# Feed forward's first tiles: first bias in four transfers, one copy moved ahead of the first Gelu, buffers cleared two tiles later

## Chip, cores and metric

One Trainium2 chip, 8 cores. Each core runs the same program on data of its own and exchanges nothing with the others. The metric is the device time of the slowest core in microseconds, the median of several executions. The kernel before took 1098.07 us (three executions, 1096.59 to 1098.36).

## What is computed

A decoder of two layers on x of 2 x 2048 rows of 512 values. Each layer is attention, cross attention on a context of 77 rows, and feed forward, each on a layernorm of x and added to x. The change is in the feed forward of layer 0:

```
def act_quant(x):
    scale = 127.0 / jnp.clip(jnp.max(jnp.abs(x), axis=-1, keepdims=True), 1e-05)
    q = jnp.clip(jnp.round(x * scale), -128.0, 127.0) / scale
...
def bitlinear(x, w, b):
    xq = act_quant(rmsnorm(x))
    wq = weight_quant(w)
    return jnp.einsum('bsd,fd->bsf', xq, wq) + b
h = bitlinear(x, w1, b1)
h = jax.nn.gelu(h, approximate=False)
return bitlinear(h, w2, b2)
```

Rows are scaled and rounded to integers, the weights are ternary, and each product is scaled back as it leaves PSUM. The attention that follows, in layer 1, runs over segments of 64 rows with a memory that is carried from one to the next.

## The kernel before, in words

Cores 0 to 3 take one batch, cores 4 to 7 the other. All 2048 rows of the batch are worked through by each of its four cores up to the attention of layer 1, since that has a state that runs along the rows; after it each core works on its own quarter. The program is a row of phases with a barrier of all engines between them. The feed forward phase `l0_ffn` (L835) begins at about 386 us of the span and ends at about 561.

The work of a phase is cut into 16 tiles of 128 rows. Each engine has a list of stages with lags, and `run_stages` issues, in iteration i, each stage in the list's order for tile i minus its lag. So the order of an engine's instructions is that of the list, and a stage that waits holds all behind it. Two buffers alternate by tile (the index p).

What one tile goes through, with its line:

- TensorE turns the tile's integers (`turn_x`, L1108); for tiles 0 to 7 they stand ready from the phase before. ScalarE copies the turned integers from PSUM (`keep_qxT`, L1063, tile f_qxT).
- TensorE does 16 up matmuls of 512 columns, four into each of four banks (`up`, L1127). VectorE scales each bank and adds the first bias, 512 columns each (`bias`, L1012): four additions for a tile, the first of which needs the bias in SBUF.
- ScalarE applies Gelu to all 2048 columns (`gelu`, L1075) and squares them with a sum (`square`, L1090); VectorE takes the largest value (`top_h`, L1019); GpSimd makes the root of the mean square (`h_root`, L912 to L916); VectorE makes the scale (`bound_h`, `inverse_h`, `scale_h`, L1027 to L1041).
- ScalarE scales (`scale_h`, L1095), GpSimd rounds (`round_h`, L923), TensorE turns (`turn_h`, L1117), ScalarE copies (`keep_qhT`, L1070), TensorE does 16 down matmuls (`down`, L1137), VectorE adds the result to x (`residual`, L1048).

In between, GpSimd adds the second bias to x (`add_b2`, L906), splits the weights of the next attention in two parts (`split_weights`, L929 and L931), and, in the stage `clear`, clears buffers of the next attention: at tile 0 the memory, the vd buffer and the causal mask (L936 to L942), at tile 8 two more (L947 to L951). Nothing in this phase reads them.

ScalarE's list is

```
run_stages(act, [(3, scale_h), (2, gelu), (1, late(integers_of_x)), (2, square), (1, keep_qxT), (3, keep_qhT)])
```

so that in iteration 2 it issues Gelu 0, square 0, and then the copy of tile 1's turned integers. TensorE's list is up (lag 2), down (4), turn_x (1), turn_h (3): in iteration 3 it begins with the up matmuls of tile 1, which need that copy. VectorE's list has scale_h (lag 3) ahead of bias (lag 2), so it makes tile 0's scale before it adds the biases of tile 1. GpSimd's list ends with clear (lag 2), behind split_weights, and begins with round_h (lag 3).

SP's queue, at the start of the phase, issues the first bias (128 x 2048, 1 MB, L881), the second bias (128 x 512, 256 KB, L882), the four weights of the next attention (L884, 1 MB each), and two small inputs. Both biases count on one semaphore, `b_in`. It is waited for by VectorE before its first bias addition and by GpSimd before its first `add_b2`, each for 32, so for both transfers.

Of the kernel before, what the change touches and what calls it, by code (L numbers as in the profile page):

```python
# [17 lines left out]
D = 512  # L18
# [18 lines left out]
def run_stages(eng, stages, n=TB):  # L37

    for i in range(n + max(lag for lag, _ in stages)):
        for lag, stage in stages:  # L40
            if 0 <= i - lag < n:
                stage(i - lag, (i - lag) % 2)


def reached(eng, sem, t, k=1, per=1):

    eng.wait_ge(sem, t * per + k)


def freed(eng, sem, t, k=1, per=1, back=2, n=TB):  # L50

    t = min(t - back, n - 1)
    if t >= 0:
        eng.wait_ge(sem, t * per + k)
# [780 lines left out]
def l0_ffn(nc, d, x, ffn, inf, attn_in, ident, identb, ones, minus_half, eps, consts):  # L835


    with ExitStack() as ctx:
        ph = Phase(nc, ctx, "f0")
        b1 = ph.sb("b1", [P, F])  # L840
        b2 = ph.sb("b2", [P, D])
        w_unit = ffn.unit
        ps = ph.banks()
        b_in = ph.sem("b_in")
        xn = ph.sb("xn", [P, 2, D])
        qx = ph.sb("qx", [P, 2, D], BF16)
        qxT = ph.sb("qxT", [P, 2, DC, P], BF16)
# [27 lines left out]
        def late(stage):  # L875

            return lambda t, p: stage(t - EARLY, p) if t >= EARLY else None

        @block.sync
        def _(sp):  # L880
            sp.dma_start(b1[:], d["b_f0_1"]).then_inc(b_in, 16)  # L881
            sp.dma_start(b2[:], d["b_f0_2"]).then_inc(b_in, 16)  # L882
            for n, name in enumerate("qkvo"):
                sp.dma_start(inf.raw[:, n], d[f"w_a1{name}"]).then_inc(attn_in[n], 16)  # L884
            sp.dma_start(inf.beta[:], d["beta"]).then_inc(inf.loaded, 16)
            sp.dma_start(inf.mine[:], d["mine"]).then_inc(inf.loaded, 16)

        @block.gpsimd
        def _(pool):
# [10 lines left out]
            def add_b2(t, p):  # L900

                if t == 0:
                    pool.wait_ge(b_in, 32)
                if t >= EARLY:
                    reached(pool, xn_ready, t - EARLY)
                tt(x[:, t], x[:, t], b2[:], ALU.add).then_inc(b2_added, 1)  # L906
# [25 lines left out]

            def clear(t, p):

                if t == 0:
                    nc.gpsimd.memset(inf.memory[:], 0.0)  # L936
                    nc.gpsimd.memset(inf.vd[:], 1.0)
                    nc.gpsimd.memset(inf.causal[:], 0.0).then_inc(causal_made, 1)
                    for s in range(2):
                        pool.wait_ge(causal_made, 1 + s)  # L940
                        half = inf.causal[s * SEG:(s + 1) * SEG]
                        nc.gpsimd.affine_select(out=half, in_=half, compare_op=ALU.is_ge, fill=NEG, base=0,  # L942
                                                pattern=[[-1, SEG]], channel_multiplier=1).then_inc(causal_made, 1)
                    pool.wait_ge(causal_made, 3)
                if t == 2 * DC:
                    pool.wait_ge(wl_made, 2 * DC)
                    nc.gpsimd.memset(inf.kdiag_flat, 0.0)  # L947
                    nc.gpsimd.memset(inf.vpair_flat, 0.0).then_inc(causal_made, 1)
                    for n in range(2):
                        pool.wait_ge(causal_made, 4 + n)  # L950
                        nc.gpsimd.memset(inf.vpair[n * SEG:(n + 1) * SEG, :, :, :, n, DK], 1.0).then_inc(causal_made, 1)  # L951
                    pool.wait_ge(causal_made, 6)

            run_stages(pool, [(3, round_h), (0, late(x_roots)), (2, h_root), (2, add_b2), (2, split_weights), (2, clear)])

        @block.vector
        def _(dve):
# [46 lines left out]
            def bias(t, p):  # L1004

                freed(dve, qh_ready, t)
                if t == 0:
                    dve.wait_ge(b_in, 32)
                for n in range(4):
                    reached(dve, h_psum, t, n + 1, 4)  # L1010
                    cols = slice(n * D, (n + 1) * D)
                    nc.vector.scalar_tensor_tensor(out=hid[:, p, cols], in0=psH(n), scalar=ffn.scale[:, t:t + 1],  # L1012
                                                   in1=b1[:, cols], op0=ALU.mult, op1=ALU.add).then_inc(h_biased, 1)
# [30 lines left out]
            def residual(t, p):  # L1044
# [5 lines left out]


            run_stages(dve, [(1, late(normalise)), (1, late(top_x)), (3, bound_h), (3, inverse_h), (3, scale_h), (2, bias),
                             (0, late(statistics)), (1, late(bound_x)), (0, late(mean_and_variance)), (1, late(quantise)),
                             (2, top_h),
# [3 lines left out]
        def _(act):  # L1058
# [35 lines left out]
                reached(act, kh_ready, t)  # L1094
                nc.scalar.activation(hid[:, p], hid[:, p], ACT.Copy, scale=ah[:, p, 3:4], bias=ROUND).then_inc(h_rounded, 1)  # L1095

            run_stages(act, [(3, scale_h), (2, gelu), (1, late(integers_of_x)), (2, square), (1, keep_qxT), (3, keep_qhT)])

        @block.tensor
        def _(pe):  # L1100
# [1663 lines left out]
```

## Time and profile before

| | |
|---|---|
| median of three executions | 1098.07 us |
| the execution that was profiled | 1097.0 us |
| its span on the slowest core (core 3) | 1095.2 us |
| spans of the eight cores | 1086.3 to 1095.2 us |
| TensorE matmul busy, core 3 | 967.0 us (88%) |
| VectorE | 762.1 us (70%) |
| ScalarE | 648.2 us (59%) |
| GpSimd | 364.4 us (33%) |

The profile is of one execution. Times are in us from the first instruction of the core that is shown, core 3 where no other is named. In a timeline a row is a run of like instructions: start, time that they take together, engine, line, operation, output and input, how many; in brackets the idle time of the engine before it and what ended it. PE is TensorE, DVE is VectorE, ACT is ScalarE, POOL is GpSimd, SP is SyncE.

### The profile page before, as it was taken

Reading aid. Unit: us, or ns where it says so; the run is one execution under the profiler, and the core shown is the slowest. Engines: PE = TensorE matmul, PEld = TensorE weight load, DVE = VectorE, ACT = ScalarE, POOL = GpSimd, SP = SyncE. Lnnn points to the kernel's source line nnn. Section 1 sums busy time; section 2 is a strip of 40 time slices with the busy share of each in tenths; the row PEclk is TensorE's granted clock in tenths of the full one; section 3 lists DMA queues with packets and bytes.
Section 4 is the critical chain, followed back from the end, with each engine's and each line's share of the span. In section 5 each row is a group of like instructions: output and inputs, shape, how many; then the busy total and the mean of one; then the engine's idle time right before and its main releaser. Section 6 shows DMA issues by size and latency. Waiting matters only on the chain. (4 is left out here: it accounts for less than half of the span.)

```text
span 1095.2 us, 25271 instructions; the slowest of 8 cores (1086.3 to 1095.2 us)
## 1 busy us (share of the span) xinstructions
PE 967.0 (88%) x9835; PEld 651.4 (59%) x9835; DVE 762.1 (70%) x1565; ACT 648.2 (59%) x1422; POOL 364.4 (33%) x636
## 2 busy tenths in 40 slices
PE   4999985899999848988869999999999995998996
PEld 1454444666666414444447778777777663577885
DVE  4435426999898636799837888888888874556553
ACT  3334372676777538888947657666666532327663
POOL 2333433222343126788730122322222233232000
PEclk9999997999999879999989999999999995899999
DMA  8400800000000060000020000100000001514550
GB/s 274 155 2 20 288 1 1 2 2 1 2 2 3 1 202 1 1 1 1 1 84 2 2 2 3 40 2 3 2 2 2 2 2 34 185 40 154 193 157 37
DMA packets 13455, 52.25 MB, mean 48 GB/s; under 512 B 2635, under 2 KB 2891, under 8 KB 10008
## 3 DMA queue, kind: packets, MB, share of 16 engines
q1 hardware_dynamic: 12904, 47.49, 13.1%
q10 hardware_dynamic: 432, 3.15, 0.9%
q8 instruction: 79, 1.29, 0.5%
q14 instruction: 40, 0.33, 0.1%
HBM read 49.58 MB, written 1.05 MB: 46 GB/s over the span
## 5 line engine op out<-in xcount | busy, mean ns | idle before, releaser
L665 ACT ACTIVATE x_probs<-x_banks,x_ntop 128x77 f32<-128x77 f32 x256 | 79.1, 336 | 28.0 <-DVE x_ntop L547 28.0
L1127 PE MATMUL f_banks<-store_first,f_qxT 128*128 128x512 bf16 x128 | 41.9, 411 | 24.2 <-ACT f_qxT L1063 24.2
L1137 PE MATMUL f_banks<-store_store,f_qhT 128*128 128x512 bf16 x256 | 57.9, 379 | 2.3 <-DVE all_x L1048 1.5
L2277 DVE TENSOR_TENSOR store_store<-store_store 128x1024 bf16<-128x1024 f32 x30 | 37.2, 1241 | 28.1 <-ACT store_store L2355 28.0
L1012 DVE SCALAR_TENSOR_TENSOR f_hid<-f_banks,store_scale,f_b 128x512 f32<-128x512 f32 x64 | 45.3, 745 | 15.9 <-DMA f_b<-in_b_f 11.2
L665 ACT ACTIVATION_READ_ACCUMULATOR x_probs<-x_banks,x_ntop 128x1 f32 x256 | 55.3, 216 | 0.0
L1872 PE MATMUL a_banks<-a_xh,store_wh 128*128 128x128 bf16 x512 | 50.5, 222 | 3.2 <-ACT a_v L1706 1.8
L2607 PE MATMUL l_banks<-all_x,store_store 128*128 128x256 bf16 x384 | 48.2, 276 | 4.2 <-DVE all_x L2333 3.2
L1872 PE MATMUL a_banks<-a_xl,store_wh 128*128 128x128 bf16 x512 | 50.3, 222 | 0.0
L1872 PE MATMUL a_banks<-a_xh,store_wl 128*128 128x128 bf16 x512 | 50.2, 221 | 0.0
L356 PE MATMUL a_banks<-a_wh,a_xl 128*128 128x512 bf16 x192 | 50.2, 384 | 0.0
L356 PE MATMUL a_banks<-a_wh,a_xh 128*128 128x512 bf16 x192 | 50.2, 384 | 0.0
L356 PE MATMUL a_banks<-a_wl,a_xh 128*128 128x512 bf16 x192 | 49.7, 382 | 0.0
L1019 DVE TENSOR_REDUCE f_ah<-f_hid 128x1 f32<-128x2048 f32 x16 | 36.6, 2285 | 15.9 <-ACT f_hid L1075 15.4
L768 PE MATMUL x_banks<-all_ident,x_probs 128*77 128x128 f32 x256 | 38.3, 283 | 10.0 <-DVE x_probs L558 10.0
L685 ACT COPY x_pT<-x_banks 77x512 f32<-77x512 f32 x64 | 35.2, 591 | 19.7 <-PE x_banks L768 19.7
L1075 ACT ACTIVATE f_hid<-f_hid 128x2048 f32<-128x2048 f32 x16 | 30.6, 1910 | 25.1 <-DVE f_hid L1012 25.1
L1137 PEld LDWEIGHTS f_banks<-store_store,f_qhT 128*128 128x128 bf16 x256 | 24.9, 98 | 32.3 <-DVE all_x L1048 1.6
L2607 PEld LDWEIGHTS l_banks<-all_x,store_store 128*128 128x128 bf16 x384 | 37.6, 99 | 10.0 <-DVE all_x L2333 4.0
L494 POOL TENSOR_TENSOR x_var_eps<-x_mv,all_eps 128x1 f32<-128x1 f32 x16 | 3.0, 189 | 117.4 <-DVE x_mv L525 117.4
L236 DVE TENSOR_SCALAR l_q_hat<-a_banks,a_rnorm 128x512 f32<-128x512 f32 x16 | 12.0, 751 | 42.9 <-POOL a_rnorm L207 42.9
L1559 DVE TENSOR_TENSOR store_memory<-a_banks,store_memory 32x132 f32<-32x132 f32 x128 | 36.8, 288 | 6.7 <-PE a_banks L1852 3.6
(419 smaller groups left out, 2906.2 us busy)
## 6 DMA issues: line engine op xcount, KB each, us to landing
store_store<-in_w_f SPq DMA_DIRECT2D x32, 512.0 KB, 3.5
store_store<-in_w_f SPq DMA_DIRECT2D x8, 1024.0 KB, 16.4
all_x<-in_x SPq DMA_DIRECT2D x16, 256.0 KB, 3.2
store_store<-in_w_x SPq DMA_DIRECT2D x4, 1024.0 KB, 10.2
store_store<-in_w_a ACTq DMA_DIRECT2D x3, 1024.0 KB, 11.0
store_store<-in_w_x0q SPq DMA_DIRECT2D x1, 1024.0 KB, 8.3
store_store<-in_w_x0k SPq DMA_DIRECT2D x1, 1024.0 KB, 11.3
store_store<-in_w_x0v SPq DMA_DIRECT2D x1, 1024.0 KB, 13.5
```

Of the source, the lines that this page charges most:

```text
L356: mm = nc.tensor.matmul(bank, s[:, p, c, :], half[:, j, c, :], start=n + c == 0, stop=n == 2 and c == DC - 1)
L665: e = nc.scalar.activation(probs[:, p, h], psS(j)[:, n], ACT.Exp, bias=ntop[:, p, h:h + 1], accum_out=total[:, p, h:h + 1])
L685: nc.scalar.copy(pT[:, g % 2].rearrange("k n t -> k (n t)"), psP(g)).then_inc(pT_ready, 1)
L768: mm = nc.tensor.transpose(psP(g)[:, n * P:(n + 1) * P], probs[:, p, g * HC + n, :], ident[:])
L1012: nc.vector.scalar_tensor_tensor(out=hid[:, p, cols], in0=psH(n), scalar=ffn.scale[:, t:t + 1], in1=b1[:, cols], op0=ALU.mult, op1=ALU.add ...
L1019: nc.vector.tensor_reduce(ah[:, p, 0:1], hid[:, p], AX_X, ALU.max, apply_absolute_value=True).then_inc(toph_ready, 1)
L1127: mm = nc.tensor.matmul(psH(n), qxT[:, p, c, :], ffn.up(c)[:, n * D:(n + 1) * D], start=c == 0, stop=c == DC - 1)
L1137: mm = nc.tensor.matmul(psY, qhT[:, p, c, :], ffn.down(c), start=c == 0, stop=c == FC - 1)
L1559: nc.vector.tensor_tensor(block, psM[r, :, g], block, ALU.add).then_inc(m_ready, 1)
L1872: mm = nc.tensor.matmul(bank[:, j * P:(j + 1) * P], w[:, weight, c, j * P:(j + 1) * P], s[:, p, c, :], start=n + c == 0, stop=n == 2 and c ...
L2277: nc.vector.tensor_tensor(wl[:, r].rearrange("p w c t -> p (w c t)"), raw[:, r], wh[:, r].rearrange("p w c t -> p (w c t)"), ALU.subtract) ...
L2607: mm = nc.tensor.matmul(psE(j), w[:, r, 1, j], s[:, g % 2], start=f == 0 and n == 0, stop=f == FC - 1 and n == 2, skip_group_check=True)
```

## The change

The first bias comes in four transfers of 512 columns, each with a semaphore of its own, and VectorE waits for quarter n before the n-th addition of tile 0. The second bias alone counts on `b_in`, and GpSimd waits for 16 there. In ScalarE's list the copy of turned integers stands in front of Gelu for tile 1, and where it was for all other tiles. The clearing of tile 0 is done at tiles 2 (the memory and vd) and 3 (the causal mask).

```diff
@@ -842,6 +842,7 @@
         w_unit = ffn.unit
         ps = ph.banks()
         b_in = ph.sem("b_in")
+        b1_in = [ph.sem(f"b1_in{n}") for n in range(4)]
         xn = ph.sb("xn", [P, 2, D])
         qx = ph.sb("qx", [P, 2, D], BF16)
         qxT = ph.sb("qxT", [P, 2, DC, P], BF16)
@@ -878,7 +879,9 @@
 
         @block.sync
         def _(sp):
-            sp.dma_start(b1[:], d["b_f0_1"]).then_inc(b_in, 16)
+            for n in range(4):
+                cols = slice(n * D, (n + 1) * D)
+                sp.dma_start(b1[:, cols], d["b_f0_1"][:, cols]).then_inc(b1_in[n], 16)
             sp.dma_start(b2[:], d["b_f0_2"]).then_inc(b_in, 16)
             for n, name in enumerate("qkvo"):
                 sp.dma_start(inf.raw[:, n], d[f"w_a1{name}"]).then_inc(attn_in[n], 16)
@@ -900,7 +903,7 @@
             def add_b2(t, p):
 
                 if t == 0:
-                    pool.wait_ge(b_in, 32)
+                    pool.wait_ge(b_in, 16)
                 if t >= EARLY:
                     reached(pool, xn_ready, t - EARLY)
                 tt(x[:, t], x[:, t], b2[:], ALU.add).then_inc(b2_added, 1)
@@ -932,9 +935,10 @@
 
             def clear(t, p):
 
-                if t == 0:
+                if t == 2:
                     nc.gpsimd.memset(inf.memory[:], 0.0)
                     nc.gpsimd.memset(inf.vd[:], 1.0)
+                if t == 3:
                     nc.gpsimd.memset(inf.causal[:], 0.0).then_inc(causal_made, 1)
                     for s in range(2):
                         pool.wait_ge(causal_made, 1 + s)
@@ -1004,9 +1008,9 @@
             def bias(t, p):
 
                 freed(dve, qh_ready, t)
-                if t == 0:
-                    dve.wait_ge(b_in, 32)
                 for n in range(4):
+                    if t == 0:
+                        dve.wait_ge(b1_in[n], 16)
                     reached(dve, h_psum, t, n + 1, 4)
                     cols = slice(n * D, (n + 1) * D)
                     nc.vector.scalar_tensor_tensor(out=hid[:, p, cols], in0=psH(n), scalar=ffn.scale[:, t:t + 1],
@@ -1094,7 +1098,16 @@
                 reached(act, kh_ready, t)
                 nc.scalar.activation(hid[:, p], hid[:, p], ACT.Copy, scale=ah[:, p, 3:4], bias=ROUND).then_inc(h_rounded, 1)
 
-            run_stages(act, [(3, scale_h), (2, gelu), (1, late(integers_of_x)), (2, square), (1, keep_qxT), (3, keep_qhT)])
+            def second(stage):
+
+                return lambda t, p: stage(t, p) if t == 1 else None
+
+            def others(stage):
+
+                return lambda t, p: stage(t, p) if t != 1 else None
+
+            run_stages(act, [(3, scale_h), (1, second(keep_qxT)), (2, gelu), (1, late(integers_of_x)), (2, square),
+                             (1, others(keep_qxT)), (3, keep_qhT)])
 
         @block.tensor
         def _(pe):
```

## Rows read from the trace of the kernel before

**Rows 1.** The cores: span and mean granted TensorE clock.

```profile
core 0: 1089.9 us, clock 0.956
...
core 3: 1095.2 us, clock 0.954
...
die 0 (median of its cores): 1091.3 us, clock 0.955
die 1 (median of its cores): 1088.2 us, clock 0.961
```

**Rows 2.** Page, costliest groups: count, busy us, mean ns, idle before and its end.

```profile
L1012 DVE SCALAR_TENSOR_TENSOR f_hid<-f_banks,store_scale,f_b 128x512 f32<-128x512 f32 x64 | 45.3, 745 | 15.9 <-DMA f_b<-in_b_f 11.2
```

**Rows 3.** Timeline of VectorE, core 3.

```profile
396.36 2.73 DVE L1012 SCALAR_TENSOR_TENSOR f_hid<-f_banks,store_scale,f_b 128x512 f32<-128x512 f32 x4 [11.22 <-DMA f_b<-in_b_f]
...
404.85 0.21 DVE L1041 TENSOR_SCALAR f_ah<-f_ah,f_rh 128x1 f32<-128x1 f32 x1
405.51 0.75 DVE L1012 SCALAR_TENSOR_TENSOR f_hid<-f_banks,store_scale,f_b 128x512 f32<-128x512 f32 x1 [0.45 <-PE f_banks L1127]
...
426.60 3.10 DVE L1012 SCALAR_TENSOR_TENSOR f_hid<-f_banks,store_scale,f_b 128x512 f32<-128x512 f32 x4
```

**Rows 4.** Timeline of ScalarE, core 3.

```profile
386.97 0.59 ACT L1063 COPY f_qxT<-f_banks 128x512 bf16<-128x512 bf16 x1 [2.33 <-PE f_banks L1108]
...
399.12 1.91 ACT L1075 ACTIVATE f_hid<-f_hid 128x2048 f32<-128x2048 f32 x1 [10.26 <-DVE f_hid L1012]
...
410.20 1.91 ACT L1075 ACTIVATE f_hid<-f_hid 128x2048 f32<-128x2048 f32 x1 [3.10 <-DVE f_hid L1012]
...
420.81 1.91 ACT L1075 ACTIVATE f_hid<-f_hid 128x2048 f32<-128x2048 f32 x1 [2.46 <-DVE f_hid L1012]
```

**Rows 5.** Timeline of TensorE's matmuls, core 3.

```profile
387.61 1.03 PE L1127 MATMUL f_banks<-store_first,f_qxT 128*128 128x512 bf16 x2 [0.68 <-ACT f_qxT L1063]
...
392.27 0.59 PE L1127 MATMUL f_banks<-store_store,f_qxT 128*128 128x512 bf16 x2
392.70 0.39 PE L1108 MATMUL f_banks<-all_identb,all_own 128*128 128x128 bf16 x4
403.59 1.03 PE L1127 MATMUL f_banks<-store_first,f_qxT 128*128 128x512 bf16 x2 [10.50 <-ACT f_qxT L1063]
...
432.43 1.06 PE L1117 MATMUL f_banks<-all_identb,f_qh 128*128 128x128 bf16 x16
```

**Rows 6.** SP's first issue; then transfers issued between 380 and 440, us to landing.

```profile
386.50 0.33 SPq L881 DMA_DIRECT2D f_b<-in_b_f  x1
...
f_b<-in_b_f SPq DMA_DIRECT2D x1, 1024.0 KB, 6.6
store_store<-in_w_a1q SPq DMA_DIRECT2D x1, 1024.0 KB, 11.3
...
f_b<-in_b_f SPq DMA_DIRECT2D x1, 256.0 KB, 9.5
```

**Rows 7.** Timeline of GpSimd, core 3.

```profile
404.26 1.26 POOL L906 TENSOR_TENSOR all_x<-all_x,f_b 128x512 f32<-128x512 f32 x1
...
407.26 0.54 POOL L936 MEMSET store_memory<- 128x528 f32 x1
407.74 0.98 POOL L937 MEMSET store_vd<- 128x1056 f32 x1
...
408.95 0.61 POOL L942 TENSOR_SCALAR_AFFINE_SELECT store_causal<-store_causal 64x64 f32<-64x64 f32 x2
...
429.26 1.90 POOL L923 TENSOR_SCALAR f_qh<-f_hid 128x2048 bf16<-128x2048 f32 x1
```

**Rows 8.** Stretches of core 3: busy by engine, granted clock (PEclk), DMA share, GB/s.

```profile
392.00:393.50 1.50, 1.09 (x9) 0.50 (x6) 0.00 (x0) 0.00 (x0) 0.00 (x0) 1.00 1.25 280
...
398.00:400.00 2.00, 0.00 (x0) 0.00 (x0) 1.08 (x2) 0.88 (x1) 0.00 (x0) 0.50 1.09 307
```

**Rows 9.** Timeline of ScalarE, core 0.

```profile
393.56 1.91 ACT L1075 ACTIVATE f_hid<-f_hid 128x2048 f32<-128x2048 f32 x1 [5.81 <-DVE f_hid L1012]
...
405.10 1.91 ACT L1075 ACTIVATE f_hid<-f_hid 128x2048 f32<-128x2048 f32 x1 [3.54 <-DVE f_hid L1012]
```

## The prediction

> **What bounds it now.** I first read the cores [rows 1]. All eight run the same program; core 3 ends last at 1095.2 us, core 0 at 1089.9. The run that was profiled took 1097.0 us, so 1.8 us lie around core 3's span, and it is 1.1 us under the median of 1098.07 against which I forecast. A measurement of this kernel can tell about 0.2%, some 2.2 us, from no change.
>
> Next the costliest groups by line [rows 2]: in feed forward the bias addition on VectorE (L1012) lost 11.2 us to the transfer of the biases in one single wait. The timelines of the four engines show it at the start of the phase. Tile 0's integers are turned and copied at 386.97 [rows 4]; its 16 up matmuls run from 387.61 to about 392.27 + 0.59 = 392.9 [rows 5]; yet the four bias additions begin only at 396.36 [rows 3]. ScalarE idles 10.26 us until the first Gelu at 399.12 [rows 4]. TensorE has the turned integers of tile 1 ready at 392.70 + 0.39 = 393.1, but their copy stands behind Gelu and square in ScalarE's order, so its up matmuls begin only at 403.59, after 10.50 us of idleness [rows 5]. VectorE is done with tile 0's scale at 404.85 + 0.21 = 405.06 and then takes tile 1's biases one at a time as the banks fill [rows 3]; Gelu 1 begins at 410.20 [rows 4]. No other work fills these holes on any engine: a first Gelu that is earlier moves everything behind it. The phase after the fill is a rigid chain from one Gelu to the next.
>
> **The change part by part, on core 3.**
>
> 1. First bias in four transfers, awaited one by one, and the second bias no longer awaited by VectorE. SP issues three more transfers. One issue takes 0.33 us [rows 6], so the second bias and all that follow start 1 to 1.4 us later (the upper end is three spacings from the first issue to the second). The first bias (1 MB) landed 6.6 us after 386.50, at 393.1; the second (256 KB) 9.5 us after its own issue, at about 396.4 [rows 6]. VectorE waited for that one. Now it needs quarter n for tile n of the banks. The last quarter is the end of the same megabyte: I take the same 393.1, plus 0.2 us for 2 KB rows in place of 8 KB ones, an estimate; its bounds are below, with the first rival. Bias addition 3 then runs 393.3 to 394.05 (one takes 0.75 us [rows 3]), and Gelu 0 starts at about 394.1: **5.0 us** earlier than 399.12. The floor is that of TensorE: matmuls end at 392.9, one addition, 393.65. Quarters 0 to 2 land before the last, and their banks fill one after another between 387.61 and 392.9, so their additions are out of the way by then, except perhaps one (0.75 us, kept for the range).
>
> 2. The copy of tile 1 ahead of Gelu 0. It costs 0.59 us of ScalarE [rows 4], and waits for the turn on TensorE, which ends at 393.1. So ScalarE is free at about 393.75, before the biases are done on core 3: it costs nothing there. Where the transfer is fast, the copy itself is the floor: Gelu 0 at 393.8 in core 3's terms. Behind this wait stand only Gelu 0 and square 0, which have no data before 393.65. What it brings: tile 1's up matmuls start near 393.8, while the clock is still granted in full (1.00, the 2.4 GHz level, in the stretch to 393.5; it had fallen to 0.50, 1.2 GHz, by 398 after TensorE had stood still since 393.1 [rows 8]). Even at tile 0's pace (387.61 to 392.9, half of it at the lower level) they end at 399.1. VectorE reaches tile 1's additions only after tile 0's scale, near 400, so all four banks are full by then and the four run back to back in 3.10 us, as they do at 426.60 [rows 3]. From Gelu 0 to Gelu 1: 404.85 − 399.12 = 5.73 to the last scale instruction, its 0.21, and 3.10 for the four: 9.0 us, against 410.20 − 399.12 = 11.08 now [rows 3, 4]. That is **2.1 us** more. The gain is not the 10.50 us of TensorE's wait: the chain through Gelu, square, root and scale stays, and only the trickle of banks behind it goes.
>
> 3. The clearing moved from tile 0 to tiles 2 and 3 on GpSimd. Removed in front of tile 0's rounding: 0.54 + 0.98 us of memsets, then a small memset and two selections of 0.61 in all, some 2.5 us with their waits, from 407.26 on [rows 7]. All this is 5.0 us earlier now, so the rounding of tile 0 can start near 402.3, right behind the weight split, and ends by 404.2. ScalarE wants its turned integers only behind Gelu 1 (from 403.1), a square as long (1.91 each, an estimate for the square) and a copy of 0.59, at 407.5: covered by 3 us. Left at tile 0, the clearing would have made that 0.8, about as much as the turn itself takes (16 transposes, from 432.43, in 1.06 us [rows 5]). Added at tile 2: 1.52 us in front of its rounding, which ran 429.26 to 431.16 [rows 7]; its turn on TensorE began at 432.43 [rows 5]. So 1.27 us are covered and at most 0.25 us come through, against ScalarE's copies, which begin later still. Tile 3 gets the rest, about 1 us, covered by the same 1.27. I take **0** for both, up to 0.25 lost. Nothing in this phase reads the cleared buffers. If the cover were gone, 1.5 and 1 us would come back, 2.5 in all.
>
> 4. GpSimd adds the second bias from 404.26 [rows 7], now 5.0 earlier, 399.3; it lands by 396.4 plus 1.4, covered. The weights for q are issued within 1 us of the first bias and land 11.3 us after that, by 398.7 [rows 6], plus up to 1.4: GpSimd wants them behind that addition (1.26 us), at 400.5. Covered.
>
> Sum for core 3: 5.0 + 2.1 = **7.1 us**, span 1088.1. Is another core then the last? Core 0's Gelu 0 came after only 5.81 us of idleness [rows 9], not 10.26; with the copy as its floor it starts 0.9 us earlier (core 3's 393.8 is 4.94 us behind the same point), and Gelu 1 follows in 9.0 instead of 405.10 − 393.56 = 11.54: 3.4 us in all, span 1086.5. Core 3 still ends last, by 1.6 us. So the profiled execution would give 1089.9, and the median 1091.0, **7.1 us less (0.65%)**.
>
> **A rule against the change.** The trace: 1 MB and the 256 KB behind it landed 3.3 us apart on core 3 [rows 6]; a fixed cost for each transfer, one after another, cannot be excluded by that row. The Trainium skill, "DMA: Bandwidth & Descriptors", sections "Anatomy of one DMA" and "Measured (HBM→SBUF ...)", puts about 2.0 us plus bytes over 436 GB/s on each transfer (taken on GpSimd's path) and advises batches of 1 MiB or more. By the page, as an estimate, four quarters strictly in turn would take 10.4 us instead of 4.4, and the change would bring about 3 us in place of 7.
>
> **Rivals.**
>
> A. *The quarters land late* (18%). The last quarter lands where the second bias did, at 396.4, the latest row at hand [rows 6]: one slow engine or small rows in a contended memory. Addition 3 ends at 397.15, Gelu 0 at 397.2, gain 1.9 + 2.1 = 4.0: 1094.1. For it: the 3.3 us lag above. Against it: most of the lag is behind the megabyte, and quarters are within it. The other bound is the floor of TensorE and the copy, 393.8: gain 7.4.
>
> B. *Another core is the last, or core 3 was unlucky in the profile only* (10%). The gain of core 0 is 3.4 us. If in most runs the last core had waited as little as core 0, the time would be 1098.1 − 3.4 = 1094.7. For it: waits differ much from core to core. Against it: a core becomes the last because its biases come late; die 0 ends 3.1 us behind die 1 at medians [rows 1].
>
> C. *The clock* (6%, of it 2% slower than before). TensorE's long hole (393.1 to 403.59) moves behind tile 1's matmuls, to about 398 to 404, and each later stretch meets the clock's changes at another moment. Die 0 at 0.955 ends 3.1 us behind die 1 at 0.961 [rows 1]: 5 us for 0.01. If core 3's mean clock fell by 0.014, from 0.954 to 0.940, all the gain would be gone; at 0.935 the time is 1098.1 − 7.1 + 9.5 = 1100.5, slower. Against it: the hole gets shorter, not longer, and all that is moved lies in some 30 us of the span. The same clock may also help: Gelu 2 came 10.61 us after Gelu 1 [rows 4], where 9.0 would do; up to 1.6 us are to be had if tile 2's matmuls meet the full clock.
>
> **The numbers.** Forecast as summed 66%: 1091.0, itself from 1089.4 (7.1 + 1.6) to 1092.2 (one bias addition and 0.25 lost). A 18%, B 10%, C 6%. The range for 8 in 10 takes in A and B at their values: 1089.2 to 1094.9. Faster by over 0.2%: 66 + 18 + 8 of B = 0.92; within 0.2%: 0.06; slower: 0.02.
>
> **What would show it.** On the core that ends last: the first bias addition waits for TensorE or for a quarter at 389 to 391, not until 396; Gelu 0 is 7.1 us behind tile 0's copy (now 12.15); the copy of tile 1 stands ahead of Gelu 0; Gelu 1 follows Gelu 0 in 9.0 us, with the additions of tile 1 in one unbroken row; the memsets appear at tiles 2 and 3, with the turn of tile 2 no later against its Gelu than before. I am wrong if the last quarter lands past 394.5 in these terms, if Gelu 1 is still over 10 us behind Gelu 0, if spans of cores 0 to 2 do not fall by 3 us or more, or if time from Gelu 1 to the end grows by over 1 us.

## The result and the profile after

The changed kernel takes 1092.86 us (median), the kernel before 1097.40 (6 executions of each, in turn): ratio 0.9959, 95% interval 0.9944 to 0.9973, so **4.5 us less** (3.0 to 6.1), where 7.1 were forecast against 1098.07. In some executions one die shows a lower granted clock and the time is over 2% longer; medians, ratios and means leave these out, two of the changed kernel's six among them (with the two its median is 1093.41). Two more sets of executions on other chips gave 0.9972 (0.9959 to 0.9984) and 0.9971 (0.9959 to 0.9983), 3.1 and 3.2 us, so 3 to 4.5 us is what the change is worth.

The cores of the profiled execution (span, granted clock):

```profile
core 0: 1083.7 us, clock 0.963
...
core 2: 1088.7 us, clock 0.959
core 3: 1085.5 us, clock 0.962
core 4: 1091.4 us, clock 0.953
...
die 0 (median of its cores): 1085.0 us, clock 0.962
die 1 (median of its cores): 1087.6 us, clock 0.957
```

Core 3, last before at 1095.2 [rows 1], now ends at 1085.5. Core 2, which took 1090.5, takes 1088.7. The last is core 4, which had ended at 1089.1. Its ScalarE (timeline):

```profile
386.31 0.58 ACT L1067 COPY f_qxT<-f_banks 128x512 bf16<-128x512 bf16 x1 [4.02 <-PE f_banks L1121]
392.52 0.58 ACT L1067 COPY f_qxT<-f_banks 128x512 bf16<-128x512 bf16 x1 [5.63 <-PE f_banks L1121]
393.13 1.28 ACT L1079 ACT_TABLE_LOAD   x1
396.93 1.91 ACT L1079 ACTIVATE f_hid<-f_hid 128x2048 f32<-128x2048 f32 x1 [2.52 <-DVE f_hid L1016]
...
405.55 1.91 ACT L1079 ACTIVATE f_hid<-f_hid 128x2048 f32<-128x2048 f32 x1 [0.63 <-DVE f_hid L1016]
...
416.57 1.91 ACT L1079 ACTIVATE f_hid<-f_hid 128x2048 f32<-128x2048 f32 x1 [2.89 <-DVE f_hid L1016]
```

Set beside [rows 4]: the copy of tile 1 stands ahead of Gelu 0, as the diff says, and Gelu 1 follows Gelu 0 in 8.62 us (before: 11.08). Two things are not as I had them. Between the early copy and Gelu 0 stands a load of ScalarE's table, 1.28 us; before, it ran in idle time right behind tile 0's copy (timeline of ScalarE, core 3 of the kernel before):

```profile
387.57 1.28 ACT L1075 ACT_TABLE_LOAD   x1
```

And Gelu 0 still waits 2.52 us for VectorE. VectorE's timeline tells why:

```profile
390.93 0.75 DVE L1016 SCALAR_TENSOR_TENSOR f_hid<-f_banks,store_scale,f_b 128x512 f32<-128x512 f32 x1 [6.45 <-DMA f_b<-in_b_f]
392.79 0.75 DVE L1016 SCALAR_TENSOR_TENSOR f_hid<-f_banks,store_scale,f_b 128x512 f32<-128x512 f32 x1 [1.11 <-DMA f_b<-in_b_f]
395.48 1.42 DVE L1016 SCALAR_TENSOR_TENSOR f_hid<-f_banks,store_scale,f_b 128x512 f32<-128x512 f32 x2 [1.94 <-DMA f_b<-in_b_f]
...
402.66 0.21 DVE L1045 TENSOR_SCALAR f_ah<-f_ah,f_rh 128x1 f32<-128x1 f32 x1
402.79 2.72 DVE L1016 SCALAR_TENSOR_TENSOR f_hid<-f_banks,store_scale,f_b 128x512 f32<-128x512 f32 x4
```

The additions wait three times for quarters. Tile 1's four additions run in one row behind the scale, where [rows 3] had them one by one. The quarters' landings (transfers issued between 380 and 440, median us to landing, then the least, median and most of all bias transfers of core 4):

```profile
f_b<-in_b_f SPq DMA_DIRECT2D x5, 256.0 KB, 8.8
store_store<-in_w_a1q SPq DMA_DIRECT2D x1, 1024.0 KB, 11.1
...
DMA to landing us min/median/max: 5.1/8.8/9.1
```

On this core a bias transfer takes up to 9.1 us, where on core 3 the whole megabyte had taken 6.6 [rows 6]. Core 4 is the worst of the eight: on the others the longest took 5.6 to 7.7 us. TensorE (timeline of matmuls, core 4):

```profile
393.16 0.60 PE L1140 MATMUL f_banks<-store_first,f_qxT 128*128 128x512 bf16 x2 [0.68 <-ACT f_qxT L1067]
...
398.03 0.39 PE L1121 MATMUL f_banks<-all_identb,all_own 128*128 128x128 bf16 x4
407.20 1.89 PE L1130 MATMUL f_banks<-all_identb,f_qh 128*128 128x128 bf16 x16 [8.78 <-POOL f_qh L926]
410.01 1.04 PE L1140 MATMUL f_banks<-store_first,f_qxT 128*128 128x512 bf16 x2 [0.93 <-ACT f_qxT L1067]
```

Tile 1's matmuls now start at 393.16 at full clock (two in 0.60 us), and the hole of 8.78 us comes behind them. The clock falls in it (PEclk is the third number from the end; stretches of core 4):

```profile
395.00:398.00 3.00, 1.72 (x8) 0.80 (x9) 1.42 (x2) 1.07 (x1) 0.00 (x0) 1.00 1.01 374
404.00:408.00 4.00, 0.80 (x8) 0.81 (x9) 2.02 (x4) 3.33 (x3) 3.14 (x3) 0.50 0.33 123
408.00:414.00 6.00, 5.07 (x21) 2.32 (x19) 3.50 (x7) 5.69 (x6) 4.12 (x8) 0.50 0.00 0
```

Tile 2's up matmuls meet the 1.2 GHz level, and Gelu 2 comes 11.02 us behind Gelu 1; from Gelu 2 to 3 it is 8.92, the steady pace. Last, GpSimd at tile 2, where the memsets now are, and its rounding right behind them; Gelu 3 is not later for it:

```profile
424.67 0.54 POOL L939 MEMSET store_memory<- 128x528 f32 x1
425.14 0.98 POOL L940 MEMSET store_vd<- 128x1056 f32 x1
...
426.24 1.90 POOL L926 TENSOR_SCALAR f_qh<-f_hid 128x2048 bf16<-128x2048 f32 x1
```

**All eight cores.** One core is a draw. This table is read off ScalarE's timeline of every core, one profiled execution of each kernel, from the start of the copy of tile 0's turned integers ("copy 0"), and for the kernels of the experiments too. G is the start of a Gelu; each cell is least to most over the eight cores:

| kernel | copy 0 to G0 | G0 to G1 | G1 to G2 | copy 0 to G3, mean |
|---|---|---|---|---|
| before | 7.69 to 12.15 | 10.39 to 11.79 | 10.31 to 10.61 | 39.9 |
| changed | 8.03 to 10.62 | 8.61 to 8.62 | 10.28 to 11.02 | 36.6 |
| changed, again | 8.04 to 9.25 | 8.61 to 8.62 | 10.53 to 11.89 | 37.3 |
| changed, third time | 8.02 to 9.11 | 8.61 to 8.62 | 10.29 to 11.07 | 36.6 |
| bias_only | 7.33 to 9.11 | 10.90 to 11.75 | 10.58 to 10.76 | 39.1 |
| copy_only | 8.03 to 11.00 | 8.61 to 8.62 | 11.16 to 12.29 | 38.3 |
| clear_back | 8.03 to 8.64 | 8.61 to 8.62 | 10.92 to 11.20 | 36.9 |
| one_transfer | 8.07 to 9.47 | 8.61 to 8.63 | 10.54 to 11.75 | 37.2 |
| table_early | 6.83 to 8.88 | 8.61 to 8.62 | 10.33 to 11.86 | 36.5 |
| quiet | 8.03 to 8.11 | 8.61 to 8.62 | 10.53 to 10.59 | 36.2 |
| bias_table_early | 6.69 to 7.77 | 8.61 to 8.62 | 11.19 to 11.73 | 36.1 |
| quiet_table | 6.75 to 7.46 | 8.61 to 8.62 | 9.47 to 11.32 | 35.4 |
| quiet_table_warm | 6.77 to 7.85 | 8.61 to 8.62 | 8.92 to 11.71 | 34.9 |

The mean core gained 39.9 − 36.6 = 3.3 us in the fill. The core with the worst wait went from 42.77 to 39.18 at Gelu 3. Core 3 itself went from 23.23 (12.15 + 11.08) to 17.02 (8.41 + 8.61) at Gelu 1, 6.2 us less. From Gelu 1 to the end the mean core took 682.8 us before and 683.0 after.

### The profile page after: what moved, and what is told of

It reads as the page before. It is cut to its first block and busy times, and to the rows that moved or that the text cites. A ratio compares the mean times of both kernels' runs of the same rounds, so it can differ in the third digit from the quotient of the medians.

```text
span 1091.4 us, 25208 instructions; the slowest of 8 cores (1083.7 to 1091.4 us)
## 1 busy us (share of the span) xinstructions
PE 960.2 (88%) x9767; PEld 652.4 (60%) x9835; DVE 761.7 (70%) x1565; ACT 647.8 (59%) x1422; POOL 364.2 (33%) x636
## 5 line engine op out<-in xcount | busy, mean ns | idle before, releaser
L2290 DVE TENSOR_TENSOR store_store<-store_store 128x1024 bf16<-128x1024 f32 x30 | 37.2, 1241 | 28.0 <-ACT store_store L2368 28.0
L1023 DVE TENSOR_REDUCE f_ah<-f_hid 128x1 f32<-128x2048 f32 x16 | 36.6, 2285 | 16.0 <-ACT f_hid L1079 15.7
L768 PE MATMUL x_banks<-all_ident,x_probs 128*77 128x128 f32 x256 | 38.3, 283 | 9.2 <-DVE x_probs L558 9.2
L2368 ACT CAST store_store<-store_store 128x1024 bf16<-128x1024 f32 x32 | 33.3, 1044 | 11.6 <-PE l_banks L2620 11.6
```

What stands on the lines that cost most here:

```text
L768: mm = nc.tensor.transpose(psP(g)[:, n * P:(n + 1) * P], probs[:, p, g * HC + n, :], ident[:])
L1023: nc.vector.tensor_reduce(ah[:, p, 0:1], hid[:, p], AX_X, ALU.max, apply_absolute_value=True).then_inc(toph_ready, 1)
L2290: nc.vector.tensor_tensor(wl[:, r].rearrange("p w c t -> p (w c t)"), raw[:, r], wh[:, r].rearrange("p w c t -> p (w c t)"), ALU.subtract) ...
```

## The experiments

Each kernel ran in five rounds beside the kernel before. Beside the ratio, which is of the slowest core, stands the mean span over all eight cores and over the executions that the ratio is taken from; with 5 to 27 executions a side the standard error of the difference is 0.2 to 0.4 us, so it tells apart what the slowest core's time cannot. Three chips were used: one for after_again, bias_only, copy_only and table_early, one for clear_back, one_transfer, quiet and bias_table_early, one for the last three.

| kernel | median us / before | ratio (95%) | mean span less than before's |
|---|---|---|---|
| after_again | 1092.9 / 1096.9 | 0.9972 (0.9959 to 0.9984) | 2.8 |
| bias_only | 1093.7 / 1096.9 | 0.9979 (0.9966 to 0.9992) | 1.3 |
| copy_only | 1094.1 / 1096.9 | 0.9988 (0.9975 to 1.0001) | 2.3 |
| table_early | 1092.9 / 1096.9 | 0.9967 (0.9953 to 0.9980) | 2.9 |
| clear_back | 1093.2 / 1096.9 | 0.9968 (0.9954 to 0.9981) | 2.9 |
| one_transfer | 1093.1 / 1096.9 | 0.9964 (0.9952 to 0.9976) | 2.7 |
| quiet | 1093.0 / 1096.9 | 0.9960 (0.9945 to 0.9976) | 4.5 |
| bias_table_early | 1092.1 / 1096.9 | 0.9958 (0.9944 to 0.9972) | 3.9 |
| after_third | 1093.2 / 1096.5 | 0.9971 (0.9959 to 0.9983) | 3.1 |
| quiet_table | 1090.8 / 1096.5 | 0.9950 (0.9930 to 0.9969) | 3.7 |
| quiet_table_warm | 1091.0 / 1096.5 | 0.9948 (0.9930 to 0.9967) | 6.1 |

**The changed kernel again.** No edit.

> The changed kernel once more, on the chip that the next three share. Measured on each core from the copy of tile 0's turned integers: Gelu 0 came 8.0 to 8.6 us behind it on seven cores and 10.6 on core 4, against 7.7 to 12.2 before; Gelu 1 came 8.6 us behind Gelu 0, against 10.4 to 11.8. Theory T (table and transfer): what holds Gelu 0 is now ScalarE's table load of 1.28 us, which stands behind the early copy, so 8.1 us is a floor on every core (386.97 + 8.1), and above it only the landing of the last quarter. Then here too most cores show 8.0 to 8.1 and a few more, and the ratio to before is 0.994 to 0.997. Rival C (clock): the expected 7.1 us were lost behind the fill, through the granted clock; then Gelu 3 to the end is longer than before on most cores (before 661.5 to 665.5).

Gelu 0 came at 8.04 to 8.11 on four cores (1, 3, 5, 6), at 8.72 to 9.25 on the four whose quarters were late. The table's floor is there. So is something of the clock's: on those same four late cores Gelu 2 came 11.7 to 11.9 us behind Gelu 1, not 10.5. Gelu 3 to the end took 661.7 to 664.7, no longer than before (661.5 to 665.5): rival C as stated, a loss behind the fill, falls.

**The first edit alone.**

```diff
-            sp.dma_start(b1[:], d["b_f0_1"]).then_inc(b_in, 16)
+            for n in range(4):
...
-                if t == 0:
-                    dve.wait_ge(b_in, 32)
                 for n in range(4):
+                    if t == 0:
+                        dve.wait_ge(b1_in[n], 16)
```

> The first edit alone: four transfers, VectorE no longer waits for the second bias; copy and clearing as before. Theory T: the table load is hidden again (Gelu 0 from 6.8 us behind the copy of tile 0 on cores whose quarters land early), Gelu 1 stays 11 to 11.8 us behind Gelu 0 because tile 1's matmuls wait for the copy. Gain on the median 2 to 3 us, most of it from the cores whose transfer was late. Rival (the second bias was never the wait, only the megabyte): Gelu 0 still at 8 to 12 us, gain under 1 us.

Gelu 0 at 7.33 to 9.11 us and no core at 10 to 12 any more; Gelu 1 as far behind it as expected. By the ratio the slowest core gains 2.3 us, as expected. The mean core gains only 1.3: most cores had never waited as long as core 3 had.

**The second edit alone.**

```diff
-            run_stages(act, [(3, scale_h), (2, gelu), (1, late(integers_of_x)), (2, square), (1, keep_qxT), (3, keep_qhT)])
+            run_stages(act, [(3, scale_h), (1, second(keep_qxT)), (2, gelu), (1, late(integers_of_x)), (2, square),
+                             (1, others(keep_qxT)), (3, keep_qhT)])
```

> The second edit alone: ScalarE's early copy, biases awaited together as before. Theory T: Gelu 0 at 8.1 us at least (table load behind the copy), as late as before (9 to 12) on cores with late transfers; Gelu 1 follows in 8.6 to 9.0 us instead of 10.4 to 11.8. Gain 1.5 to 2.5 us. Rival (the clearing on GpSimd, now with less cover, delays tile 0's rounding and takes the gain back at tile 2): Gelu 2 comes over 11.5 us behind Gelu 1.

As expected at Gelu 0 (8.03 on the best core, 11.00 on the worst) and from Gelu 0 to Gelu 1 (8.6): 2.3 us on the mean core, 1.3 by the ratio for the slowest, whose interval just includes 1. For the slowest core the two edits cannot be told apart (2.3 and 1.3 us, overlapping intervals). The mean core gains 2.8 to 3.1 us from both together, no more than the 1.3 and 2.3 of the two alone. The rival has a part of the truth: Gelu 2 comes 11.2 to 12.3 us behind Gelu 1. On this kernel's core 4 the table load is seen between copy and Gelu, and the late biases behind it:

```profile
394.27 0.59 ACT L1063 COPY f_qxT<-f_banks 128x512 bf16<-128x512 bf16 x1 [5.59 <-PE f_banks L1117]
394.88 1.28 ACT L1075 ACT_TABLE_LOAD   x1
398.32 1.91 ACT L1075 ACTIVATE f_hid<-f_hid 128x2048 f32<-128x2048 f32 x1 [2.17 <-DVE f_hid L1012]
```

**The third edit undone.**

```diff
-                if t == 2:
+                if t == 0:
                     nc.gpsimd.memset(inf.memory[:], 0.0)
                     nc.gpsimd.memset(inf.vd[:], 1.0)
-                if t == 3:
                     nc.gpsimd.memset(inf.causal[:], 0.0).then_inc(causal_made, 1)
```

> The changed kernel with the clearing left at tile 0. Theory P (it matters a little): tile 0's rounding on GpSimd starts 2.4 us later, its turn on TensorE then runs into the time of tile 2's up matmuls, and Gelu 2 comes 11.1 to 11.3 us behind Gelu 1 where the changed kernel has 10.5 (with the copy alone it was 11.16 to 11.19 on the cores with early biases, and VectorE waited 1.69 us for TensorE before tile 2's first addition). Loss 0.6 us against the changed kernel. Rival (as I forecast, cover of 0.8 us is left): no difference in Gelu 1 to Gelu 2.

Gelu 1 to Gelu 2: 10.92 to 11.20 us, as expected, against 10.5 on the cores of the changed kernel with early biases. On TensorE (core 2 of this kernel) the turn of tile 0 now runs right up to tile 2's matmuls, which start 5.7 us behind Gelu 1 (403.18), where the changed kernel has 4.5 (410.01 − 405.55 on core 4, and as much on core 5, whose bias was early):

```profile
407.21 1.89 PE L1129 MATMUL f_banks<-all_identb,f_qh 128*128 128x128 bf16 x16 [10.06 <-POOL f_qh L926]
408.90 1.06 PE L1139 MATMUL f_banks<-store_first,f_qxT 128*128 128x512 bf16 x2
```

On the mean core it is 2.9 us under before, like the changed kernel's 2.8 and 3.1. So the move is worth 0.5 to 0.7 us between Gelu 1 and Gelu 2 on cores with equally early biases, and nothing that the spans can tell. What it does on late cores this run does not show, as none of its cores had Gelu 0 later than 8.64.

**One transfer, its own semaphore.**

```diff
-            for n in range(4):
-                cols = slice(n * D, (n + 1) * D)
-                sp.dma_start(b1[:, cols], d["b_f0_1"][:, cols]).then_inc(b1_in[n], 16)
+            sp.dma_start(b1[:], d["b_f0_1"]).then_inc(b1_in[0], 16)
...
-                    if t == 0:
-                        dve.wait_ge(b1_in[n], 16)
+                    if t == 0 and n == 0:
+                        dve.wait_ge(b1_in[0], 16)
```

> The changed kernel with the first bias in one transfer again, on a semaphore of its own, the second bias not awaited by VectorE. Theory L (splitting costs landing time: 512 rows of 2 KB instead of 128 of 8 KB): the megabyte lands 4.7 to 6.6 us after its issue as before, 4.2 to 6.1 us behind tile 0's copy; four additions of 2.73 us follow, so Gelu 0 comes at the table's floor of 8.1 to 8.9 us, no core over 9; the median is the changed kernel's or up to 0.5 us less. Rival Q (splitting is what brings the gain): Gelu 0 over 9 us on most late cores, median 1 us or more above the changed kernel's.

8.07 to 9.47 us; ratio and mean span as the changed kernel's. Theory L holds, but for three cores at 9.11 to 9.47, over its bound of 9; on these three the megabyte took 7.0 to 7.1 us, against 6.6 at most in the kernel before. The split brings nothing that can be measured. The likely reason, argued and not tested, is that what it wins in order (additions between landings) it loses in the landing of the last quarter. What the first edit brings is that VectorE no longer waits for the second bias.

**The table loaded in idle time.**

```diff
+            def table(t, p):
+
+                if t == 0:
+                    nc.scalar.activation(spare[:], eps[:], ACT.Gelu)
...
-                             (1, others(keep_qxT)), (3, keep_qhT)])
+                             (1, others(keep_qxT)), (1, table), (3, keep_qhT)])
```

> The changed kernel with a Gelu of one column behind the copy of tile 0, so that the table is loaded in idle time ahead of the early copy. Theory T: Gelu 0 at 6.8 to 7.4 us behind the copy of tile 0 where the quarters land early, 0.7 to 1.3 us less than in the changed kernel on those cores; where the last quarter is late, nothing. Median 0.5 to 1.3 us below the changed kernel's of this call. Rival (the transfers hold every core): Gelu 0 stays at 8 us or more everywhere, no difference.

ScalarE of core 0:

```profile
385.66 0.58 ACT L1068 COPY f_qxT<-f_banks 128x512 bf16<-128x512 bf16 x1 [2.33 <-PE f_banks L1127]
386.26 1.28 ACT L1109 ACT_TABLE_LOAD   x1
387.55 0.20 ACT L1109 ACTIVATE f_spare<-all_eps 128x1 f32<-128x1 f32 x1
391.77 0.58 ACT L1068 COPY f_qxT<-f_banks 128x512 bf16<-128x512 bf16 x1 [4.01 <-PE f_banks L1127]
392.49 1.91 ACT L1080 ACTIVATE f_hid<-f_hid 128x2048 f32<-128x2048 f32 x1
```

The load is hidden and Gelu 0 comes 6.83 us behind copy 0 on cores 0 and 5: the floor of 8.1 was the table. On the other six the quarters hold it (7.68 to 8.88). The median is the changed kernel's, against my 0.5 to 1.3 us less: the core that ends last is not one that the table held.

**A quiet queue.**

```diff
+            sp.wait_ge(b1_in[3], 16)
             sp.dma_start(b2[:], d["b_f0_2"]).then_inc(b_in, 16)
             for n, name in enumerate("qkvo"):
```

> The changed kernel, but SP issues the second bias and the weights only when all four quarters have landed. Theory O (the quarters are slow because the 4 MB of weights behind them share the engines and the memory): all quarters land within 5.5 us of their issue, Gelu 0 at 8.1 on all cores, slowest core 1 to 2 us earlier; the weights for q come later, about 400 to 402, and may hold GpSimd up to 1.5 us. Rival N (the quarters are slow because of the neighbours' transfers and the many small rows): landings as in the changed kernel, Gelu 0 up to 9 or more on some cores.

The quarters land early. The weights for q are issued later, but take less time from their issue, and GpSimd waits for them on one core only, for 0.27 us (core 0 of this kernel):

```profile
f_b<-in_b_f SPq DMA_DIRECT2D x5, 256.0 KB, 3.3
store_store<-in_w_a1q SPq DMA_DIRECT2D x1, 1024.0 KB, 5.0
```

Over the eight cores the median of the bias transfers is 3.2 to 4.5 us here and 4.0 to 8.8 in the changed kernel, that of the weights for q 5.0 to 7.5 and 8.6 to 11.2. All eight cores have Gelu 0 at 8.03 to 8.11 us, where in the three profiled executions of the changed kernel 12 of 24 cores lay over 8.2: what is issued right behind the bias, the second bias and the 4 MB of weights, was what made it late. All cores hold their weights back here, so this doesn't tell a core's own from its neighbours'. The mean span is 4.5 us under before, 1.4 to 1.7 more than the changed kernel's on other chips and 1.8 more than one_transfer's on the same one. Not all of that is in the fill: in the one profiled execution of each, quiet is 1.0 us ahead of one_transfer at Gelu 3 (36.2 and 37.2), and from there its cores took 661.7 to 662.7 us, those of one_transfer 663.5 to 665.8. The median is not lower: twelve executions lay between 1089.1 and 1095.4 us, and in the four over 1094 the last core had a mean clock of 0.953.

**No bias transfer in the phase, and the table early.** The first four tiles of q_hat lie in the bias's tile, and the phase before loads the bias there once they are read:

```diff
+        @block.sync
+        def _(sp):
+            sp.wait_ge(moved_ready, 4)
+            sp.dma_start(b1[:], d["b_f0_1"]).then_inc(b1_in, 16)
...
+                q_hat = Tiles(b1[:].rearrange("p (t n) -> p t n", t=4), l0.sb("q_hat", [P, TB - 4, D]))
```

> The changed kernel with no bias transfer in this phase: the first bias is loaded in the phase before, into the space of the first four tiles of q_hat once they are read (its tile lies there, and that of the later inner weights), and the Gelu table is loaded behind tile 0's copy. Theory T: Gelu 0 at the floor of TensorE and the copy, 6.8 to 6.9 us behind tile 0's copy, on all eight cores; Gelu 3 at 35.5 to 36.5; median 1.5 to 2.5 us below the changed kernel's, since the core that ends last gains most. Rival C (what ends last is set by the clock and by when the phase starts): Gelu 0 as early as said on all cores, but the median not more than 1 us lower.

Gelu 0 at 6.69 to 6.78 us on five cores and at 7.75 to 7.77 on cores 3, 4 and 5, with TensorE as the wait: there tile 0's up matmuls ran longer at the low level. The median is 0.7 to 1.0 us under the changed kernel's, which was run on other chips: the rival's "not more than 1 us". Gelu 1 to Gelu 2 grew to 11.2 and 11.7 us.

**Both holds removed.** The edits of quiet and table_early together; the changed kernel was its base on the same chip.

> The changed kernel again, as the base for the two kernels that share its chip. Mean over all cores 2.8 to 3.3 us under the kernel before, slowest core 3 to 4 us under it (after_again: 1092.9 against 1096.9 in the undisturbed runs).

> The changed kernel with both of the other holds removed: SP issues the second bias and the weights only behind the four quarters, and the table is loaded behind tile 0's copy. Theory T and O together: Gelu 0 at 6.8 to 7.3 us behind tile 0's copy on all cores (with the quiet queue alone 8.03 to 8.11, with the early table alone 6.83 to 8.88); mean over all cores 1 us under the quiet kernel's difference to before (4.5), so 5 to 5.7; slowest core 4.5 to 5.5 us under before. Rival C: what TensorE's clock takes at tile 2 grows by as much as Gelu 0 comes earlier, so Gelu 1 to Gelu 2 takes 11.1 to 11.8 us instead of 10.5, and the mean gains nothing over the quiet kernel.

Gelu 0 at 6.75 to 7.46 us. But Gelu 1 to Gelu 2 took 10.8 to 11.3 us on seven cores (9.47 on core 0). Rival C's mechanism, then: against quiet those cores have Gelu 0 about 1.1 us earlier and lose 0.3 to 0.8 of it between Gelu 1 and Gelu 2. The mean core is 3.7 us under before, no more than quiet's 4.5. The median, 1090.8 of five executions, is 2.4 us under the changed kernel's on the same chip, but its interval of the ratio overlaps that kernel's.

**TensorE kept at work in its hole.** 24 extra matmuls, whose output is overwritten:

```diff
+            def warm(t, p):
+
+                if t == 0:
+                    for _ in range(24):
+                        nc.tensor.matmul(psY, identb[:], ffn.up(0)[:, 0:D], start=True, stop=True)
...
-            run_stages(pe, [(2, up), (4, down), (1, turn_x), (3, turn_h)])
+            run_stages(pe, [(2, up), (4, down), (1, turn_x), (3, warm), (3, turn_h)])
```

> The kernel quiet_table with 24 matmuls of 512 columns added in TensorE's hole behind the turn of tile 2, into the bank that tile 0's down matmuls overwrite later; they are extra work whose output is not used. Theory C (tile 2's up matmuls meet the 1.2 GHz level because TensorE stands still for 6 to 9 us before them, and that costs 1.5 to 2.7 us between Gelu 1 and Gelu 2): the matmuls of tile 2 run in 0.22 us each, Gelu 1 to Gelu 2 takes 8.9 to 9.3 us, mean over all cores 1.5 us or more under quiet_table's. Rival (the low level at tile 2 has another cause, or the added work delays tile 0's turn by more than it saves): Gelu 1 to Gelu 2 at 10.5 or more.

TensorE of core 2:

```profile
397.11 5.34 PE L1164 MATMUL f_banks<-store_first,all_identb 128*128 128x512 bf16 x24
403.70 1.07 PE L1137 MATMUL f_banks<-all_identb,f_qh 128*128 128x128 bf16 x16 [1.25 <-POOL f_qh L928]
406.50 0.60 PE L1147 MATMUL f_banks<-store_first,f_qxT 128*128 128x512 bf16 x2 [1.74 <-ACT f_qxT L1069]
```

and of core 0 of the same execution:

```profile
404.95 1.07 PE L1137 MATMUL f_banks<-all_identb,f_qh 128*128 128x128 bf16 x16 [1.24 <-POOL f_qh L928]
407.75 1.04 PE L1147 MATMUL f_banks<-store_first,f_qxT 128*128 128x512 bf16 x2 [1.73 <-ACT f_qxT L1069]
```

On cores 2, 4, 5 and 6 tile 2's matmuls run at full clock and Gelu 2 comes 8.92 us behind Gelu 1, the steady pace; those cores end at 1080.4 to 1083.5 us. On the other four the clock falls just ahead of tile 2's matmuls or at their start (10.6 to 11.7 us; spans 1087.0 to 1089.6); they are the four whose Gelu 0 was late, 7.60 to 7.85 us behind copy 0 against 6.77 to 6.84. Where the low level lasts longer it costs more. On core 0 two of tile 2's matmuls take 0.60 us again only at 413.56, 5.81 us behind the first, and Gelu 2 comes after 11.70; on core 3 it is at 411.02, 3.85 us behind the first, and Gelu 2 comes after 10.61. So the clock that tile 2's matmuls meet is the cause of what Gelu 1 to Gelu 2 takes over 8.9 us. Why it fell on four cores and not on the others is open: core 0 had the same two rests behind the extra matmuls, 1.24 and 1.73 us, as core 2 (1.25 and 1.74). The mean core gains 2.4 us over quiet_table. The slowest gains nothing that can be told (1091.0 and 1090.8, ratios 0.9948 and 0.9950), since half the cores are spared nothing. Both are the fastest kernels of the study, against 1093.2 for the changed one on the same chip.

## Why the prediction was right or wrong

Direction and range were right (1089.2 to 1094.9); the size was not: 4.5 us for 7.1, and 3.1 and 3.2 on two more chips. The time lies outside the forecast as summed, from 1089.4 to 1092.2 (1092.0 by its own terms, 0.75 and 0.25 on 1091.0), and inside the range only because that took in rivals A and B at 1094.1 and 1094.7; each of them was part of what happened. Two of the signs of being wrong came true as well: on core 4 the last quarter landed at 396.8 in the prediction's terms, past 394.5, and the span of core 2 fell by 1.8 us, less than 3. By its steps:

1. *First bias in four transfers, 5.0 us* failed in size. The step took the last quarter to land with the megabyte, 6.6 us after the first issue, and it was up to 10.3: on core 4 SP's first issue was at 385.84, and the last two additions ended at 396.90, so the last quarter was there by about 396.15. That is rival A, which put Gelu 0 10.2 us behind copy 0 (10.6 measured); quiet shows the cause, the second bias and the weights issued behind the bias. The 0.2 us that the step added for smaller rows stands in no row of any run. one_transfer shows that not awaiting the second bias, not the splitting, is what counts. The Trainium skill's advice in "DMA: Bandwidth & Descriptors", section "Measured (HBM→SBUF ...)", to batch to 1 MiB agrees with the runs in that splitting brought nothing. The fixed cost of the section "Anatomy of one DMA", taken one transfer after another, did not show: in the quiet kernel, whose SP waits for all four quarters, the second bias was issued 5.4 to 7.4 us behind the first quarter on the eight cores, not 10.4. The 10.3 us of core 4 in the changed kernel are no sign of it, since the same four transfers were in sooner on its seven other cores, where Gelu 0 came at 8.03 to 8.57. With that page's estimate of 10.4 us the prediction's own sum would also have given 3.6 us (399.12 − 397.65, and 2.1), not about 3.
2. *The copy costs nothing* missed the table load. It stands in front of the first Gelu in program order, and a copy moved ahead of that Gelu pushes it out of idle time: floor 8.1 us instead of 6.8. I had the row of it in the trace of before and did not ask what the moved instruction was moved past. It cost the early cores up to 1.3 us, the last core nothing. On core 3 too Gelu 0 stood 8.4 us behind the copy, not 7.1, for the last quarter and not for the table.
3. *Gelu 0 to Gelu 1 in 9.0 us* was right on all cores (8.6), and *2.1 us more* too: 2.5 on the mean core.
4. *Clearing at tiles 2 and 3 for 0* was right: the rounding at tile 2 is later by the memsets and Gelu 3 is not. The cover of 0.8 us that I left to the old place was not there; moving it is worth 0.5 to 0.7 us where the bias is early.
5. *Core 3 still ends last* failed, and with it the sum. In 61 executions of the kernel before, each of the eight cores was the last at least three times (core 2 in 14, core 3 in 10). The time is the worst of eight draws of when the phase starts, how late the bias is and which clock is granted, and my sum was the gain of the core with the worst draw in one execution. For core 3 itself it nearly held (6.2 us less at Gelu 1), but another core was then the last. The mean core's gain in the fill, 3.3 us, is what my working gave for core 0 (3.4), not for core 3 (7.1); rival B said so and had 10%.
6. *The clock* was no rival for a slower kernel but a term: Gelu 1 to Gelu 2 did not fall from 10.6 to 9.0, as might be had, and rose to 11.0 and 11.9 on the cores whose Gelu 0 was late. That lateness is enough for it is seen in after_again: on all eight cores the first eight matmuls of tile 0 met the low level and the rest the high one, and still it was 11.7 to 11.9 on the four cores with late quarters and 10.5 to 10.6 on the others. Over 61 executions before and 22 of the changed kernel, cores with a mean clock of 0.956 or less ended at 1092.6 and 1090.5 us, those with 0.961 or more at 1088.8 and 1084.7. These are not the same cores: the first group shrank from 35% to 22% of them and the second grew from 23% to 39%, so the two differences are not what the change gave to each.

**Behind the fill.** Cores take 661.2 to 666.0 us from Gelu 3 to the end, with the same program, and that is more than all that is left in the fill. The traces tell where a part of it goes. In the changed kernel core 3 took 661.6 and core 7 665.4. A Gelu that starts on both at 478.6 is followed by the next at 491.19 on core 3 and 492.68 on core 7, and the third BATCH_NORM_STATS2 of the next phase (L1503, VectorE) starts at 569.05 and 572.25. So 3.2 of the 3.8 us have arisen by then, in two short places, and there the granted clock differs (first core 3, then core 7):

```profile
482.00:492.00 10.00, 7.95 (x45) 4.52 (x46) 8.15 (x18) 7.74 (x8) 9.23 (x18) 0.83 0.00 0
550.00:570.00 20.00, 13.17 (x124) 10.30 (x125) 7.20 (x22) 8.78 (x15) 2.73 (x10) 0.83 0.35 115
...
482.00:492.00 10.00, 7.99 (x38) 4.24 (x39) 6.89 (x12) 6.87 (x7) 9.23 (x18) 0.66 0.00 0
550.00:570.00 20.00, 12.58 (x91) 8.62 (x89) 4.92 (x16) 7.58 (x10) 2.73 (x10) 0.74 0.34 115
```

So here too time goes where the granted clock is lower, and what is done in the fill may touch it: in quiet_table_warm the four cores that kept the clock at tile 2 had it at 1.00 from 482 to 492 too and took 661.2 to 661.8 us from Gelu 3 to the end; the other four had 0.83 and took 663.1 to 665.6. That is one execution. What decides which core loses its clock is open.

## What to carry to other kernels

When the time is that of the slowest of eight cores, work the gain out for every core and take the maximum again; the longest wait in one trace is partly a draw, and its full length is not what its removal returns. When an instruction is moved ahead of another, ask also what stands directly in front of that other one: a load of its table stays there and loses its cover. A transfer that is awaited should be issued and landed before the large ones that are not; here that, in one line, brought the mean core 1.8 us against one_transfer on the same chip, and splitting it brought nothing that could be told.

## What the runs showed of the hardware

A hole of TensorE is paid where it ends. In the changed kernel, with 7.7 to 8.8 us of rest behind tile 1's matmuls, tile 2's matmuls ran at 1.2 GHz at first and Gelu 2 came 1.4 to 3.0 us later than at the steady 8.92. 24 matmuls in the hole took that away on four of eight cores, those whose Gelu 0 was early, and on none of the others, though on two of these (cores 3 and 7) the clock had risen by tile 0's ninth matmul, as on the four. The bias transfers of 256 KB took 3.2 to 4.5 us at the median of a core with nothing issued right behind them, and 4.0 to 8.8 with the second bias and 4 MB behind them, although all four quarters were issued first. ScalarE's table load took 1.28 us on every core of every run; in table_early the instruction that needed the table started 0.01 us behind its end.
